# Attention block on one core: another order of the weight set-up, and the last half's sums, low parts and stores moved

## The chip, the cores and the metric

One core of a Trainium2 chip (trn2). The metric is the device time of one launch in microseconds; one profiled execution of the kernel, with its trace, stands beside it.

## The reference

The input x is 32 images of 256 channels and 32 x 32 positions, float32. With N = 1024 positions in an image:

```python
qkv = einsum('oc,bchw->bohw', w_in, x) + b_in      # w_in 768 x 256
q, k, v = split(qkv, 3, axis=1)
scores = einsum('bchw,bcHW->bhwHW', q, k) / sqrt(256)
attn = softmax(scores over all 1024 positions HW)
h = einsum('bhwHW,bcHW->bchw', attn, v)
out = einsum('oc,bchw->bohw', w_out, h) + b_out + x
```

## The kernel before

**Algebra.** The weights are folded once, at the start. `at` is w_q and w_k multiplied together, so that the scores of an image are x times `g`, with `g` = `at` x; `wv` is w_v and w_out multiplied together, so that the values come out already projected; `gq`, `cqk`, the last column of `wv` and `fb` carry the biases (`fb` is added to the residual). Every float32 operand of the large products is held as a high part (rounded) and a low part (what the rounding left), and each product runs in three passes: low-high, high-low, high-high (`PASSES`).

**Tiling.** An image is a batch. Its 1024 query positions are two halves of 512; its 1024 key positions are eight tiles of 128, two to a chunk. PSUM has four banks for projections and scores (`ring`), two for values (`pv`), and one each for the running maximum (`mx`) and its broadcast (`mb`).

**Who does what** in a half: TensorE makes scores into the ring (L624) and, a half later, values (L652); ScalarE copies the scores to SBUF (`take_scores`, L346), takes the exponentials (L355) and rounds them to high parts `e_hi` (L362); VectorE takes the running maximum over the eight tiles (`max_step_of`, L426), brings it to all partitions (`maximum_everywhere`, L564), subtracts it (L490), and divides by the sum (`divide`, L549: `quad_sum`, `gather_sum`, `invert`, `spread_rden`, then `scale_output` for each of two output blocks of 128 channels); GpSimd makes the low parts `e_lo` (`split_p`, L253), sums the exponentials over the key tiles (`sum_chunk` and `sum_pair`, L259 and L266), makes the low parts of x (L247) and adds the residual to the scaled output (`add_residual`, L271). SP loads x and stores the output in halves (`load`, `store`).

**The order** is written out by hand for each engine in its `batch` function. TensorE: scores of half 0, values of the former image's half 1, scores of half 1, values of half 0, projections of the next image. Batch 0 and batch 31 stand outside the loop, which runs two images to a turn.

**The start.** SP issues w_out, the q and k rows of w_in, x of image 0 in two parts, the v rows, then x of image 1; ScalarE's queue issues the two biases. Weight row t * 128 + p goes to partition p, 1 KB a row. TensorE (L680 to L711) transposes w_out, waits for the q and k rows and for the biases, then makes one-column products of the biases (28 passes), then `at`, then `wv`, and then projects. VectorE (L524 to L547) copies or splits each result.

**The end, last half of image 31.** GpSimd only sums: the low parts are made by VectorE (`split_p`, L496), between the subtractions and the division of the half before. TensorE makes the last values in the ring (`values(..., ring, tail=True)`, L732). VectorE then divides, scales both blocks and adds the residual itself (L594 to L600); SP stores the half in one transfer of 512 KB and waits for it (L243).

Of the kernel before, what the change touches and what calls it, by code (L numbers as in the profile page):

```python
# [24 lines left out]
F32 = mybir.dt.float32  # L25
F32R = mybir.dt.float32r
ALU = mybir.AluOpType
# [4 lines left out]
def attention_program(nc, x, w_in, b_in, w_out, b_out, out):  # L32
# [63 lines left out]
    w_in_v = w_in.rearrange("(t p) c -> p t c", p=P)  # L96
    w_out_v = w_out.rearrange("(t p) c -> p t c", p=P)
    b_in_v = b_in.rearrange("(t p) -> p t", p=P)
    b_out_v = b_out.rearrange("(t p) -> p t", p=P)

    with ExitStack() as ctx:
# [52 lines left out]
        w_cols = mx[:, 0:2 * CB + 1]  # L154
# [13 lines left out]
        w_cols_full = sem("w_cols_full")  # L168
        w_cols_ready = sem("w_cols_ready")
# [24 lines left out]
        e_lo_tail = sem("e_lo_tail")  # L194
# [17 lines left out]
        @block.sync  # L212
        def _(sp):
            def load(b):

                wait(sp, x_fb, CB * b)
                for th in range(HALVES):
                    part = slice(th * QH, (th + 1) * QH)
                    sp.dma_start(raw[:, :, part], x_v[b, :, :, part]).then_inc(x_loaded[th], 16)

            def store(b, j):
                sp.wait_ge(o_ready, HALVES * b + j + 1)
                sp.dma_start(out_v[b, :, :, j * QH:(j + 1) * QH], o[j][:]).then_inc(out_stored[j], 16)
# [4 lines left out]
            sp.dma_start(win[:, 2 * CB:, :], w_in_v[:, 2 * CB:, :]).then_inc(wv_loaded, 16)  # L228
# [90 lines left out]
        def _(act):  # L319
# [57 lines left out]
            for dst, src in ((bin_, b_in_v), (bout, b_out_v)):  # L377
                act.dma_start(dst[:], src, allow_slow_non_contiguous=True).then_inc(b_loaded, 16)
# [5 lines left out]
            act.wait_ge(w_cols_ready, 3)  # L384
# [40 lines left out]
        def _(dve):  # L425
# [38 lines left out]
            def quad_sum(h):  # L464

                dve.wait_ge(sum_step, SUMS * (h + 1))
                nc.vector.transpose(dsum_t[:], dsum[:]).then_inc(dsum_turned, 1)
                dve.wait_ge(dsum_turned, h + 1)
                nc.vector.reduce_sum(quads[:, 0, :], dsum_t[:], AX.X).then_inc(qsum_ready, 1)

# [25 lines left out]
            def split_p(h, j, c):  # L496
                part = slice(CHUNK * c, CHUNK * (c + 1))
                dve.wait_ge(e_hi, CHUNKS * h + c + 1)
                nc.vector.tensor_tensor(e["lo"][:, part, :], s[j][:, part, :], e["hi"][:, part, :].bitcast(F32),  # L499
                                        ALU.subtract).then_inc(e_lo_tail, 1)  # L500

# [20 lines left out]

            at_ps = ring[1][:].rearrange("p (t c) -> p t c", t=CB)  # L524
            dve.wait_ge(b_loaded, 16 * 2)
            nc.vector.tensor_tensor(bqbk[:], bin_[:, 0:CB], bin_[:, CB:2 * CB], ALU.mult).then_inc(bqbk_ready, 1)
            dve.wait_ge(wout_t_full, 1)
            nc.vector.tensor_copy(wout_t[:], ring[0][:].rearrange("p (t c) -> p t c", t=CB)).then_inc(wout_t_ready, 1)
            dve.wait_ge(w_cols_full, 1)
            nc.vector.tensor_copy(gq[:], w_cols[:, 0:CB]).then_inc(w_cols_ready, 1)  # L530
            nc.vector.tensor_copy(cqk[:], w_cols[:, 2 * CB:2 * CB + 1]).then_inc(w_cols_ready, 1)
            nc.vector.tensor_tensor(fb[:], w_cols[:, CB:2 * CB], bout[:], ALU.add).then_inc(w_cols_ready, 1)
# [3 lines left out]
            nc.vector.tensor_tensor(at["lo"][:], at_ps, at["hi"][:].bitcast(F32), ALU.subtract).then_inc(at_ready, 1)  # L536
            dve.wait_ge(wv_full, 1)
# [7 lines left out]
            dve.wait_ge(w_cols_ready, 3)  # L545
# [23 lines left out]
            def batch(b, par, first=False, last=False):  # L569
                h = HALVES * b  # L570
                if not first:
                    divide(b - 1, 0, range(SCALES))
                for kt in range(1, KT):
                    max_step_of(b, 0, kt)
                    if not first and kt <= CB:
                        divide(b - 1, 0, [SCALES + kt - 1])
                maximum_everywhere(h)
                for c in range(CHUNKS):
                    subtract_max(h, 0, c)
                if not first:  # L580
                    divide(b - 1, 1, range(DIVIDE))
                for kt in range(1, KT):
                    max_step_of(b, 1, kt)
                maximum_everywhere(h + 1)
                if last:
                    for c in range(CHUNKS - 1):
                        subtract_max(h + 1, 1, c)
                    split_p(h + 1, 1, 0)
                    subtract_max(h + 1, 1, CHUNKS - 1)
                    for c in range(1, CHUNKS):  # L590
                        split_p(h + 1, 1, c)
                        divide(b, 0, [c - 1])
# [3 lines left out]
                    dve.wait_ge(o_ready, HALVES * B - 1)  # L596
                    for ob in range(CB):
                        dve.wait_ge(o_scaled, CB * (h + 1) + ob + 1)
                        add = nc.vector.tensor_tensor(o[1][:, ob, :], o[1][:, ob, :], res[par][:, ob, QH:], ALU.add)
                    add.then_inc(o_ready, 1)  # L600
# [14 lines left out]
        def _(pe):  # L615
# [36 lines left out]
            def values(b, j, par, banks=pv, tail=False):  # L652

                h = HALVES * b + j
                for kt in range(KT):
                    if kt % CHUNK == 0:
                        c = kt // CHUNK
                        if tail:
                            pe.wait_ge(e_lo_tail, c + 1)
                        else:  # L660
                            pe.wait_ge(e_lo, CHUNKS * h + c + 1)
                    for ob in range(CB):
                        if kt == 0 and banks is pv:
                            wait(pe, o_scaled, CB * (h - 1) + ob + 1)
                        for i, (a, m_) in enumerate(PASSES):
                            last = nc.tensor.matmul(banks[ob][:], v[par][a][:, kt, ob * P:(ob + 1) * P], e[m_][:, kt, :],  # L666
# [20 lines left out]
            pe.wait_ge(qk_loaded, 16)  # L687
            pe.wait_ge(b_loaded, 16 * 2)

            for c in range(CB):  # L690
                weights(w_cols[:, c:c + 1], lambda t: wq(t, c), bk)
                weights(ring[2 + c][:, C:C + 1], lambda t: wk(t, c), bq)
            pe.wait_ge(bqbk_ready, 1)
            weights(w_cols[:, 2 * CB:2 * CB + 1], lambda t: ones[:], lambda t: bqbk[:, t:t + 1])
            pe.wait_ge(wout_t_ready, 1)
            for c in range(CB):
                last = weights(w_cols[:, CB + c:CB + c + 1], lambda t: wout_t[:, t, c * P:(c + 1) * P], bv)
            last.then_inc(w_cols_full, 1)
            for c in range(CB):
                last = weights(ring[1][:, c * C:(c + 1) * C], lambda t: wk(t, c), lambda t: win[:, t, :])  # L700
            last.then_inc(at_full, 1)
# [30 lines left out]
            values(B - 1, 1, 1, ring, tail=True)  # L732
# [21 lines left out]
```

## Time and profile before

| | us |
|---|---|
| median of 3 runs (lowest, highest) | 1814.24 (1814.12, 1814.78) |
| the profiled execution, its own time | 1813.84 |
| its span, first to last instruction | 1812.0 |
| TensorE matmuls busy | 1794.6 |
| GpSimd busy | 1442.5 |
| VectorE busy | 1386.0 |
| ScalarE busy | 1182.5 |

Times in the trace count from the span's start. The profiled execution's own time is 1.8 us over its span; both ends of the launch lie around it. PE is TensorE's matmuls, PEld its loads of weights, DVE VectorE, ACT ScalarE, POOL GpSimd, SP the engine whose queue issues most transfers (SPq). Matmuls are pipelined, so that the time of one runs on beside the next: the rate of a row of equal matmuls is read from their starts. L620 is the line in `product` (projections and scores), L666 the one in `values`, L675 the one in `weights` (the set-up). A float32 product of the set-up shows as two matmuls, called two passes here.

### The profile page before, as it was taken

How to read it: one execution, taken by the hardware profiler on the slowest of the kernel's cores; microseconds unless marked ns; L12 is line 12 of the kernel's file. 1: busy time of each engine (PE TensorE's matmuls, PEld its weight loads, DVE VectorE, ACT ScalarE, POOL GpSimd, SP SyncE). 2: the span in 40 equal slices, each digit the busy share in tenths (PEclk: the TensorE clock that was granted, in tenths of full speed). 3: DMA queues.
4: the chain of work that ended last, by engine and by line, in shares of the span. 5: the costliest groups of instructions: out<-in, count | busy, mean ns of one | idle time of the engine just before them, and what ended most of it. 6: DMA issues, size and time to landing. Idle time of an engine off the chain costs nothing.

```text
span 1812.0 us, 27846 instructions
## 1 busy us (share of the span) xinstructions
PE 1794.6 (99%) x8496; PEld 1493.6 (82%) x8496; DVE 1386.0 (76%) x2577; ACT 1182.5 (65%) x1793; POOL 1442.5 (80%) x644
## 2 busy tenths in 40 slices
PE   8999999999999999999999999999999999999997
PEld 7788888888888888888888888888888888888886
DVE  4777877778777787777787777877778777778778
ACT  4766666766766766666667676666666666665764
POOL 1887778977779777798777897777987778877777
PEclk9999999999999999999999999999999999999999
DMA  2011110011110111101111101111011110011100
GB/s 70 1 48 47 47 35 33 25 46 46 35 46 12 46 46 46 35 23 35 46 46 35 46 12 46 46 35 46 12 46 46 46 35 28 30 46 46 35 24 35
DMA packets 36961, 68.38 MB, mean 38 GB/s; under 512 B 3152, under 2 KB 4176, under 8 KB 36944
## 3 DMA queue, kind: packets, MB, share of 16 engines
q1 hardware_dynamic: 35888, 68.17, 10.8%
q8 instruction: 9, 0.15, 0.0%
q10 hardware_dynamic: 1056, 0.00, 0.0%
q14 instruction: 8, 0.07, 0.0%
HBM read 34.61 MB, written 33.55 MB: 38 GB/s over the span
## 4 chain that ended last, share of the span: by engine, by line
PE 96%; DVE 2%; POOL 1%; ACT 0%; DMA 0%; issue 0%; DVEq 0%; SPq 0%
PE ring L620 58%; PE pv L666 38%; POOL e_lo L256 1%; DVE e_lo L499 0%; PE ring L675 0%; DVE s L493 0%; DMA win<-in_L_conv_w_in 0%; PE mx L675 0%; ACT e_hi L367 0%; POOL x_lo L250 0%; POOL dsum L263 0%; DVE m L455 0%; DVE den L478 0%; DVE mb L461 0%; ACT g_hi L339 0%
## 5 line engine op out<-in xcount | busy, mean ns | idle before, releaser
L256 POOL TENSOR_TENSOR e_lo<-s,e_hi 128x1024 fp32r<-128x1024 f32 x252 | 599.3, 2411 | 332.2 <-ACT e_hi L367 332.2
L353 ACT ACTIVATE s<-ring,sk 128x512 f32<-128x512 f32 x512 | 352.7, 690 | 269.9 <-PE ring L620 269.8
L360 ACT ACTIVATE s<-s 128x1024 f32<-128x1024 f32 x256 | 271.0, 1059 | 254.7 <-DVE s L493 250.4
L666 PE MATMUL pv<-e_hi,v_lo 128*128 128x512 f32 x1008 | 398.7, 395 | 1.4 <-POOL e_lo L256 1.4
L666 PE MATMUL pv<-e_hi,v_hi 128*128 128x512 f32 x1008 | 398.2, 395 | 0.0
L666 PE MATMUL pv<-e_lo,v_hi 128*128 128x512 f32 x1008 | 398.0, 395 | 0.0
L436 DVE TENSOR_TENSOR mx<-mx,s 128x512 f32<-128x512 f32 x384 | 268.3, 699 | 122.2 <-ACT s L353 116.4
L263 POOL TENSOR_TENSOR dsum<-dsum,s 128x1024 f32<-128x1024 f32 x128 | 310.4, 2425 | 13.9
L620 PE MATMUL ring<-x_hi,g_lo 128*128 128x512 f32 x1024 | 316.2, 390 | 0.0
L620 PE MATMUL ring<-x_lo,g_hi 128*128 128x512 f32 x1024 | 315.7, 390 | 0.0
L620 PE MATMUL ring<-x_hi,g_hi 128*128 128x512 f32 x1024 | 315.5, 389 | 0.0
L493 DVE TENSOR_TENSOR s<-s,mb 128x1024 f32<-128x1024 f32 x256 | 295.5, 1215 | 2.2
L367 ACT CAST e_hi<-s 128x1024 fp32r<-128x1024 f32 x256 | 266.5, 1041 | 0.1
L666 PEld LDWEIGHTS pv<-e_hi,v_lo 128*128 128x128 f32 x1008 | 189.0, 188 | 47.3 <-POOL e_lo L256 1.8
L666 PEld LDWEIGHTS pv<-e_hi,v_hi 128*128 128x128 f32 x1008 | 188.9, 187 | 46.6
L666 PEld LDWEIGHTS pv<-e_lo,v_hi 128*128 128x128 f32 x1008 | 188.9, 187 | 45.8
L620 PEld LDWEIGHTS ring<-x_lo,g_hi 128*128 128x128 f32 x1024 | 192.2, 188 | 40.7
L620 PEld LDWEIGHTS ring<-x_hi,g_hi 128*128 128x128 f32 x1024 | 192.3, 188 | 40.4
L507 DVE SCALAR_TENSOR_TENSOR g_lo<-ring,gq,g_hi 128x512 fp32r<-128x512 f32 x128 | 96.1, 751 | 164.3 <-ACT g_hi L339 164.3
L620 PEld LDWEIGHTS ring<-x_hi,g_lo 128*128 128x128 f32 x1024 | 190.0, 188 | 38.4 <-DVE v_lo L511 0.2
L511 DVE TENSOR_TENSOR v_lo<-ring,v_hi 128x256 fp32r<-128x256 f32 x256 | 107.9, 422 | 69.3 <-ACT v_hi L344 66.6
L250 POOL TENSOR_TENSOR x_lo<-raw,x_hi 128x1024 fp32r<-128x1024 f32 x64 | 152.9, 2419 | 7.8 <-ACT x_hi L325 7.8
(75 smaller groups left out, 2411.8 us busy)
## 6 DMA issues: line engine op xcount, KB each, us to landing
raw<-in_x SPq DMA_DIRECT2D x64, 512.0 KB, 4.5
out<-o SPq DMA_DIRECT2D x64, 512.0 KB, 2.8
win<-in_L_conv_w_in SPq DMA_DIRECT2D x1, 512.0 KB, 5.7
wout<-in_L_conv_w_out SPq DMA_DIRECT2D x1, 256.0 KB, 3.3
win<-in_L_conv_w_in SPq DMA_DIRECT2D x1, 256.0 KB, 7.3
bin<-in_L_conv_b_in ACTq DMA_DIRECT2D x1, 3.0 KB, 3.9
bout<-in_L_conv_b_out ACTq DMA_DIRECT2D x1, 1.0 KB, 5.5
```

Of the source, the lines that this page charges most:

```text
L250: nc.gpsimd.tensor_tensor(xs["lo"][:, :, part], raw[:, :, part], xs["hi"][:, :, part].bitcast(F32), ALU.subtract).then_inc(x_lo, 1)
L256: nc.gpsimd.tensor_tensor(e["lo"][:, part, :], s[j][:, part, :], e["hi"][:, part, :].bitcast(F32), ALU.subtract).then_inc(e_lo, 1)
L263: nc.gpsimd.tensor_tensor(dsum2[:], a, s[j][:, CHUNK * c:CHUNK * (c + 1), :], ALU.add).then_inc(sum_step, 1)
L353: nc.scalar.activation(s[j][:, kt, :], ring[kt % RING][:], ACT.Identity, bias=sk[:, kt:kt + 1]).then_inc(scores_out, 1)
L360: nc.scalar.activation(s[j][:, part, :], s[j][:, part, :], ACT.Exp, scale=SCALE).then_inc(exp_done, 1)
L367: nc.scalar.copy(e["hi"][:, part, :], s[j][:, part, :]).then_inc(e_hi, 1)
L436: nc.vector.tensor_tensor(mx[:], mx[:], s[j][:, kt, :], ALU.max).then_inc(max_step, 1)
L493: nc.vector.tensor_tensor(part, part, mb[:].unsqueeze(1).broadcast_to([P, CHUNK, QH]), ALU.subtract).then_inc(sub_done, 1)
L507: nc.vector.scalar_tensor_tensor(out=g["lo"][:, i, part], in0=ring[t % RING][:], scalar=gq[:, i:i + 1], in1=g["hi"][:, i, part].bitcast(F3 ...
L511: nc.vector.tensor_tensor(v[par]["lo"][:, i, :], ring[t % RING][:, 0:C], v[par]["hi"][:, i, :].bitcast(F32), ALU.subtract).then_inc(proj_o ...
L620: last = nc.tensor.matmul(dst, stationary(a, cb), moving(m_, cb), start=(i == 0), stop=(i == len(steps) - 1))
L666: last = nc.tensor.matmul(banks[ob][:], v[par][a][:, kt, ob * P:(ob + 1) * P], e[m_][:, kt, :], start=(kt == 0 and i == 0), stop=(kt == KT ...
```

## The change

- **Start.** Weight row n * 256 + 2 p + t goes to partition p, so that each partition reads two neighbouring rows in one piece of 2 KB; the biases of w_in come in the same order, two elements in one piece; the transposes of w_out read every second column. TensorE makes `at` first, then `gq` and `cqk`, the bias column of `wv`, `wv`, and at last `fb`, which has a bank (`mb`) and semaphores of its own. VectorE follows the same order.
- **Last half.** GpSimd makes the low parts with the same `split_p` as in every other half, and no sums. VectorE makes four subtractions in a row, then the first half's division, then sums the eight tiles of exponentials in the PSUM bank of the maximum (`tail_sum_step`), then divides. TensorE goes tile by tile over the first three chunks, and block by block over the last one.
- **Output.** Each block of 128 channels is scaled, gets its residual and is stored by itself.

```diff
-    w_in_v = w_in.rearrange("(t p) c -> p t c", p=P)
+    w_in_v = w_in.rearrange("(n p t) c -> p n t c", p=P, t=CB)
-    b_in_v = b_in.rearrange("(t p) -> p t", p=P)
+    b_in_v = b_in.rearrange("(n p t) -> p n t", p=P, t=CB)
...
-        w_cols = mx[:, 0:2 * CB + 1]
+        w_cols = mx[:, 0:CB + 1]
+        f_cols = mb[:, 0:CB]
...
 # SP
-            sp.dma_start(win[:, 0:2 * CB, :], w_in_v[:, 0:2 * CB, :]).then_inc(qk_loaded, 16)
+            sp.dma_start(win[:, 0:2 * CB, :].rearrange("p (n t) c -> p n t c", t=CB),
+                         w_in_v[:, 0:2]).then_inc(qk_loaded, 16)
...
-            for b in (B - 2, B - 1):
-                for j in range(HALVES):
-                    store(b, j)
             for j in range(HALVES):
-                sp.wait_ge(out_stored[j], 16 * B)
+                store(B - 2, j)
+            store(B - 1, 0)
+            for ob in range(CB):
+                sp.wait_ge(o_tail, ob + 1)
+                sp.dma_start(out_v[B - 1, :, ob, QH:], o[1][:, ob, :]).then_inc(out_stored[1], 16)
+            sp.wait_ge(out_stored[0], 16 * B)
+            sp.wait_ge(out_stored[1], 16 * (B + 1))
 # GpSimd, batch
+                for c in range(CHUNKS):
+                    split_p(h + 1, 1, c)
                 if not last:
-                    for c in range(CHUNKS):
-                        split_p(h + 1, 1, c)
-                for c in range(1, CHUNKS):
-                    sum_chunk(h + 1, 1, c)
-                sum_pair(h + 1)
+                    for c in range(1, CHUNKS):
+                        sum_chunk(h + 1, 1, c)
+                    sum_pair(h + 1)
 # ScalarE, before keep_residual(0, 0)
-            act.wait_ge(w_cols_ready, 3)
+            act.wait_ge(fb_ready, 1)
 # VectorE
+            def tail_sum_step(h, kt):
+                dve.wait_ge(exp_done, CHUNKS * h + kt // CHUNK + 1)
+                if kt == 1:
+                    nc.vector.reduce_sum(mx[:], s[1][:, 0:2, :].rearrange("p k q -> p q k"),
+                                         AX.X).then_inc(sum_tail, 1)
+                else:
+                    dve.wait_ge(sum_tail, kt - 1)
+                    nc.vector.tensor_tensor(mx[:], mx[:], s[1][:, kt, :], ALU.add).then_inc(sum_tail, 1)
...
+            def finish_tail(b, par, ob):
+                h = HALVES * b + 1
+                dve.wait_ge(pv_tail, ob + 1)
+                dve.wait_ge(rb_ready, h + 1)
+                dve.wait_ge(out_stored[1], 16 * b)
+                nc.vector.tensor_tensor(o[1][:, ob, :], ring[ob][:], rb[:].rearrange("p b j -> p (b j)"),
+                                        ALU.mult).then_inc(o_scaled, 1)
+                dve.wait_ge(x_fb, CB * (b + 1))
+                dve.wait_ge(o_scaled, CB * h + ob + 1)
+                nc.vector.tensor_tensor(o[1][:, ob, :], o[1][:, ob, :], res[par][:, ob, QH:],
+                                        ALU.add).then_inc(o_tail, 1)
...
                 if last:
-                    for c in range(CHUNKS - 1):
+                    for c in range(CHUNKS):
                         subtract_max(h + 1, 1, c)
-                    split_p(h + 1, 1, 0)
-                    subtract_max(h + 1, 1, CHUNKS - 1)
-                    for c in range(1, CHUNKS):
-                        split_p(h + 1, 1, c)
-                        divide(b, 0, [c - 1])
-                    divide(b, 0, range(CHUNKS - 1, DIVIDE))
-                    divide(b, 1, range(DIVIDE), ring)
...
+                    divide(b, 0, range(DIVIDE))
+                    for kt in range(1, KT):
+                        tail_sum_step(h + 1, kt)
+                    quad_sum(h + 1, tail=True)
+                    gather_sum(h + 1)
+                    invert(h + 1)
+                    spread_rden(h + 1)
                     for ob in range(CB):
...
+                        finish_tail(b, par, ob)
 # TensorE
+            def values_tail(b, par):
...
+                for c in range(CHUNKS - 1):
+                    pe.wait_ge(e_lo, CHUNKS * (HALVES * b + 1) + c + 1)
+                    for kt in range(CHUNK * c, CHUNK * (c + 1)):
+                        for ob in range(CB):
+                            last = pair(kt, ob)
+                    last.then_inc(pv_done, 1)
+                pe.wait_ge(e_lo, CHUNKS * (HALVES * b + 2))
+                for ob in range(CB):
+                    for kt in range(KT - CHUNK, KT):
+                        last = pair(kt, ob)
+                    last.then_inc(pv_tail, 1)
...
-                                               wout[:, ob, t * P:(t + 1) * P], ident[:])
+                                               wout[:, ob, t:C:CB], ident[:])
             last.then_inc(wout_t_full, 1)
             pe.wait_ge(qk_loaded, 16)
-            pe.wait_ge(b_loaded, 16 * 2)
-            for c in range(CB):
-                weights(w_cols[:, c:c + 1], lambda t: wq(t, c), bk)
-                weights(ring[2 + c][:, C:C + 1], lambda t: wk(t, c), bq)
-            pe.wait_ge(bqbk_ready, 1)
-            weights(w_cols[:, 2 * CB:2 * CB + 1], lambda t: ones[:], lambda t: bqbk[:, t:t + 1])
-            pe.wait_ge(wout_t_ready, 1)
-            for c in range(CB):
-                last = weights(w_cols[:, CB + c:CB + c + 1], lambda t: wout_t[:, t, c * P:(c + 1) * P], bv)
-            last.then_inc(w_cols_full, 1)
             for c in range(CB):
                 last = weights(ring[1][:, c * C:(c + 1) * C], lambda t: wk(t, c), lambda t: win[:, t, :])
             last.then_inc(at_full, 1)
+            pe.wait_ge(b_loaded, 16 * 2)
+            for c in range(CB):
+                weights(w_cols[:, c:c + 1], lambda t: wq(t, c), bk)
+            pe.wait_ge(bqbk_ready, 1)
+            weights(w_cols[:, CB:CB + 1], lambda t: ones[:], lambda t: bqbk[:, t:t + 1]).then_inc(w_cols_full, 1)
+            for c in range(CB):
+                weights(ring[2 + c][:, C:C + 1], lambda t: wk(t, c), bq)
+            pe.wait_ge(wout_t_ready, 1)
             pe.wait_ge(wv_loaded, 16)
             for c in range(CB):
                 last = weights(ring[2 + c][:, 0:C], lambda t: wv_in(t, c), lambda t: wout_t[:, t, :])
             last.then_inc(wv_full, 1)
+            for c in range(CB):
+                last = weights(f_cols[:, c:c + 1], lambda t: wout_t[:, t, c * P:(c + 1) * P], bv)
+            last.then_inc(f_cols_full, 1)
```

## Rows read from the trace of the kernel before

**Rows 1.** The page, chain that ended last: share of the span by engine.

```profile
PE 96%; DVE 2%; POOL 1%; ACT 0%; DMA 0%; issue 0%; DVEq 0%; SPq 0%
```

**Rows 2.** The chain in order of time, one batch of the loop: start, us, what.

```profile
1624.11 22.32 PE ring L620 x120
1646.44 11.20 PE pv L666 x48
1657.64 10.92 PE ring L620 x48
```

**Rows 3.** Timeline of TensorE, first 20 us: start, us, engine, line, what [idle before].

```profile
4.09 1.12 PE L684 MATMUL ring<-ident,wout 128*128 128x128 f32 x4 [4.09 <-DMA wout<-in_L_conv_w_out]
6.96 1.01 PE L675 MATMUL mx<-bin,win 128*128 128x1 f32 x4 [1.75 <-DMA win<-in_L_conv_w_in]
...
11.25 1.84 PE L675 MATMUL mx<-bin,wout_t 128*128 128x1 f32 x8
12.95 3.62 PE L675 MATMUL ring<-win 128*128 128x256 f32 x8
16.41 1.89 PE L675 MATMUL ring<-wout_t,win 128*128 128x256 f32 x8
18.09 0.73 PE L620 MATMUL ring<-x_hi,at_lo 128*128 128x512 f32 x2
```

**Rows 4.** Stretches of the start: busy us of PE, PEld, DVE, ACT, POOL; PEclk, DMA, GB/s.

```profile
4.00:5.30 1.30, 1.12 (x4) 0.72 (x4) 0.00 (x0) 0.00 (x0) 0.00 (x0) 1.00 0.87 209
5.30:6.90 1.60, 0.00 (x0) 0.00 (x0) 0.14 (x2) 0.00 (x0) 0.00 (x0) 1.00 0.89 304
6.90:9.00 2.10, 2.04 (x10) 2.04 (x10) 0.62 (x2) 0.84 (x1) 0.00 (x0) 1.00 1.03 394
```

**Rows 5.** Timeline of all engines, first 20 us: the halves of x and of `at`.

```profile
9.29 4.65 POOL L250 TENSOR_TENSOR x_lo<-raw,x_hi 128x1024 fp32r<-128x1024 f32 x2 [7.80 <-ACT x_hi L325]
...
9.54 1.04 ACT L325 CAST x_hi<-raw 128x1024 fp32r<-128x1024 f32 x1 [0.33 <-DMA raw<-in_x]
...
16.61 0.69 DVE L534 CAST at_hi<-ring 128x512 fp32r<-128x512 f32 x1 [3.19 <-PE ring L675]
17.34 0.69 DVE L536 TENSOR_TENSOR at_lo<-ring,at_hi 128x512 fp32r<-128x512 f32 x1
```

**Rows 6.** Timeline of VectorE, last 44 us.

```profile
1767.60 0.70 DVE L467 STREAM_TRANSPOSE dsum_t<-dsum 128x512 f32<-128x512 f32 x1
...
1771.77 1.29 DVE L520 TENSOR_TENSOR o<-pv,rb 128x512 f32<-128x512 f32 x2
1772.98 1.28 DVE L432 TENSOR_REDUCE mx<-s 128x512 f32<-128x1024 f32 x1
...
1780.59 0.70 DVE L436 TENSOR_TENSOR mx<-mx,s 128x512 f32<-128x512 f32 x1 [0.66 <-ACT s L353]
1781.33 0.72 DVE L441 STREAM_TRANSPOSE mx_t<-mx 128x512 f32<-128x512 f32 x1
...
1785.18 3.48 DVE L493 TENSOR_TENSOR s<-s,mb 128x1024 f32<-128x1024 f32 x3
...
1807.49 1.28 DVE L599 TENSOR_TENSOR o<-o,res 128x512 f32<-128x512 f32 x2
```

**Rows 7.** Timeline of GpSimd, ScalarE and TensorE, last 44 us.

```profile
1767.53 9.52 POOL L256 TENSOR_TENSOR e_lo<-s,e_hi 128x1024 fp32r<-128x1024 f32 x4 [9.62 <-ACT e_hi L367]
...
1786.93 1.30 POOL L269 TENSOR_TENSOR dsum<-dsum 128x512 f32<-128x512 f32 x1
...
1792.27 6.55 POOL L263 TENSOR_TENSOR dsum<-dsum,s 128x1024 f32<-128x1024 f32 x2
...
1787.53 1.05 ACT L367 CAST e_hi<-s 128x1024 fp32r<-128x1024 f32 x1
...
1790.88 0.39 PE L666 MATMUL ring<-e_hi,v_lo 128*128 128x512 f32 x1
```

**Rows 8.** Waits of SP's queue: who waited for whom, us in total, times, longest.

```profile
SPq L243 <- DMA out<-o: 2.4, 1, 2.4
```

More of the change, by code:

```diff
@@ L168, in attention_program @@
         w_cols_full = sem("w_cols_full")
+        f_cols_full = sem("f_cols_full")
+        fb_ready = sem("fb_ready")
         w_cols_ready = sem("w_cols_ready")
@@ L193, in attention_program @@
         e_lo = sem("e_lo")
-        e_lo_tail = sem("e_lo_tail")
+        pv_tail = sem("pv_tail")
+        sum_tail = sem("sum_tail")
+        o_tail = sem("o_tail")
         pv_done = sem("pv_done")
@@ L225, in _ @@
             sp.dma_start(wout[:], w_out_v).then_inc(wout_loaded, 16)
-            sp.dma_start(win[:, 0:2 * CB, :], w_in_v[:, 0:2 * CB, :]).then_inc(qk_loaded, 16)
+            sp.dma_start(win[:, 0:2 * CB, :].rearrange("p (n t) c -> p n t c", t=CB),
+                         w_in_v[:, 0:2]).then_inc(qk_loaded, 16)
             load(0)
-            sp.dma_start(win[:, 2 * CB:, :], w_in_v[:, 2 * CB:, :]).then_inc(wv_loaded, 16)
+            sp.dma_start(win[:, 2 * CB:, :].rearrange("p (n t) c -> p n t c", t=CB),
+                         w_in_v[:, 2:]).then_inc(wv_loaded, 16)
             load(1)
@@ L374, in exponentials @@
                         round_p(h, j, c - 1)
-            for dst, src in ((bin_, b_in_v), (bout, b_out_v)):
-                act.dma_start(dst[:], src, allow_slow_non_contiguous=True).then_inc(b_loaded, 16)
+            for dst, src in ((bin_[:].rearrange("p (n t) -> p n t", t=CB), b_in_v), (bout[:], b_out_v)):
+                act.dma_start(dst, src, allow_slow_non_contiguous=True).then_inc(b_loaded, 16)
             for th in range(HALVES):
@@ L462, in spread_max, with quad_sum @@
                                     m[:].unsqueeze(2).broadcast_to([P, QB, SQ])).then_inc(mb_ready, 1)
-            def quad_sum(h):
-                dve.wait_ge(sum_step, SUMS * (h + 1))
-                nc.vector.transpose(dsum_t[:], dsum[:]).then_inc(dsum_turned, 1)
+            def quad_sum(h, tail=False):
+                if tail:
+                    dve.wait_ge(sum_tail, KT - 1)
+                else:
+                    dve.wait_ge(sum_step, SUMS * (h + 1))
+                nc.vector.transpose(dsum_t[:], mx[:] if tail else dsum[:]).then_inc(dsum_turned, 1)
                 dve.wait_ge(dsum_turned, h + 1)
                 nc.vector.reduce_sum(quads[:, 0, :], dsum_t[:], AX.X).then_inc(qsum_ready, 1)
+            def tail_sum_step(h, kt):
[3 more added lines that the diff above has]
+                                         AX.X).then_inc(sum_tail, 1)
+                else:
+                    dve.wait_ge(sum_tail, kt - 1)
+                    nc.vector.tensor_tensor(mx[:], mx[:], s[1][:, kt, :], ALU.add).then_inc(sum_tail, 1)
             def gather_sum(h):
@@ L494, in subtract_max @@
                                         ALU.subtract).then_inc(sub_done, 1)
[L496 to L500, printed above, removed]
             def split_proj(b, par, t):
@@ L521, in scale_output @@
                                         ALU.mult).then_inc(o_scaled, 1)
+            def finish_tail(b, par, ob):
[9 more added lines that the diff above has]
+                                        ALU.add).then_inc(o_tail, 1)
             at_ps = ring[1][:].rearrange("p (t c) -> p t c", t=CB)
+            dve.wait_ge(wout_t_full, 1)
+            nc.vector.tensor_copy(wout_t[:], ring[0][:].rearrange("p (t c) -> p t c", t=CB)).then_inc(wout_t_ready, 1)
             dve.wait_ge(b_loaded, 16 * 2)
             nc.vector.tensor_tensor(bqbk[:], bin_[:, 0:CB], bin_[:, CB:2 * CB], ALU.mult).then_inc(bqbk_ready, 1)
[L527 to L532, printed above, removed]
             dve.wait_ge(at_full, 1)
@@ L536, in _ @@
             nc.vector.tensor_tensor(at["lo"][:], at_ps, at["hi"][:].bitcast(F32), ALU.subtract).then_inc(at_ready, 1)
+            dve.wait_ge(w_cols_full, 1)
+            nc.vector.tensor_copy(gq[:], w_cols[:, 0:CB]).then_inc(w_cols_ready, 1)
+            nc.vector.tensor_copy(cqk[:], w_cols[:, CB:CB + 1]).then_inc(w_cols_ready, 1)
             dve.wait_ge(wv_full, 1)
@@ L544, in _ @@
                                         wv["hi"][:, cb, 0:C + 1].bitcast(F32), ALU.subtract).then_inc(wv_ready, 1)
-            dve.wait_ge(w_cols_ready, 3)
+            dve.wait_ge(w_cols_ready, 2)
+            dve.wait_ge(f_cols_full, 1)
+            nc.vector.tensor_tensor(fb[:], f_cols, bout[:], ALU.add).then_inc(fb_ready, 1)
             for t in range(PROJ):
@@ L650, in project, with pair, values @@
                 last.then_inc(ring_full, 1)
-            def values(b, j, par, banks=pv, tail=False):
+            def values_tail(b, par):
+                def pair(kt, ob):
+                    for i, (a, m_) in enumerate(PASSES):
+                        last = nc.tensor.matmul(ring[ob][:], v[par][a][:, kt, ob * P:(ob + 1) * P], e[m_][:, kt, :],
+                                                start=(kt == 0 and i == 0),
+                                                stop=(kt == KT - 1 and i == len(PASSES) - 1))
+                    return last
+                for c in range(CHUNKS - 1):
[9 more added lines that the diff above has]
+                    last.then_inc(pv_tail, 1)
+            def values(b, j, par):
                 h = HALVES * b + j
@@ L657, in values @@
                         c = kt // CHUNK
[L658 to L661, printed above, removed]
+                        pe.wait_ge(e_lo, CHUNKS * h + c + 1)
                     for ob in range(CB):
-                        if kt == 0 and banks is pv:
+                        if kt == 0:
                             wait(pe, o_scaled, CB * (h - 1) + ob + 1)
                         for i, (a, m_) in enumerate(PASSES):
-                            last = nc.tensor.matmul(banks[ob][:], v[par][a][:, kt, ob * P:(ob + 1) * P], e[m_][:, kt, :],
+                            last = nc.tensor.matmul(pv[ob][:], v[par][a][:, kt, ob * P:(ob + 1) * P], e[m_][:, kt, :],
                                                     start=(kt == 0 and i == 0),
@@ L684, in _ @@
                     last = nc.tensor.transpose(ring[0][:, t * C + ob * P:t * C + (ob + 1) * P],
-                                               wout[:, ob, t * P:(t + 1) * P], ident[:])
+                                               wout[:, ob, t:C:CB], ident[:])
             last.then_inc(wout_t_full, 1)
             pe.wait_ge(qk_loaded, 16)
+            for c in range(CB):
+                last = weights(ring[1][:, c * C:(c + 1) * C], lambda t: wk(t, c), lambda t: win[:, t, :])
+            last.then_inc(at_full, 1)
             pe.wait_ge(b_loaded, 16 * 2)
@@ L691, in _ @@
                 weights(w_cols[:, c:c + 1], lambda t: wq(t, c), bk)
+            pe.wait_ge(bqbk_ready, 1)
+            weights(w_cols[:, CB:CB + 1], lambda t: ones[:], lambda t: bqbk[:, t:t + 1]).then_inc(w_cols_full, 1)
+            for c in range(CB):
                 weights(ring[2 + c][:, C:C + 1], lambda t: wk(t, c), bq)
-            pe.wait_ge(bqbk_ready, 1)
-            weights(w_cols[:, 2 * CB:2 * CB + 1], lambda t: ones[:], lambda t: bqbk[:, t:t + 1])
             pe.wait_ge(wout_t_ready, 1)
-            for c in range(CB):
-                last = weights(w_cols[:, CB + c:CB + c + 1], lambda t: wout_t[:, t, c * P:(c + 1) * P], bv)
-            last.then_inc(w_cols_full, 1)
-            for c in range(CB):
-                last = weights(ring[1][:, c * C:(c + 1) * C], lambda t: wk(t, c), lambda t: win[:, t, :])
-            last.then_inc(at_full, 1)
             pe.wait_ge(wv_loaded, 16)
@@ L731, in _ @@
             pe.wait_ge(scores_out, SCORES * B)
-            values(B - 1, 1, 1, ring, tail=True)
+            values_tail(B - 1, 1)
 INPUTS = ["x", "L0_conv_w_in", "L0_conv_b_in", "L0_conv_w_out", "L0_conv_b_out"]
```

4 lines of the change are left out of this document (removed).

## The prediction

> **What bounds the kernel now.** I read the chain that ended last first, by engine and then piece by piece. TensorE holds 96% of it [rows 1], and in the loop its pieces join without a gap: projections and scores, then values, 120 and 48 products at a time [rows 2]. The reader is to see that nothing done to another engine inside the loop can show in the time, so the change counts only where it touches the two ends: the set-up before the first projection at 18.09, and what follows the last scores. The diff leaves the batches between as they were.
>
> **The set-up, by the timeline of TensorE** [rows 3]. The transposes of w_out run from 4.09. VectorE's two halves of `at`, which the projections also need, are done at 18.03 [rows 5], just as TensorE is free.
>
> **Two-KB rows.** While q and k come in as rows of 1 KB among the tiny pieces of the biases, the stretches show 209 and 304 GB/s; the next one, with x in rows of 2 KB and w_v's start, shows 394 [rows 4]. w_out has landed at 4.09; 524 KB at 394 GB/s need 1.33 us, which gives 5.42, and the bias pieces, half as many for b_in, share those queues. I take 5.5 for the start of `at`. The bounds are 5.2, where the transposes end (4.09 plus 1.12) [rows 3], and 6.96, no gain. I stay near the early end because the 394 row is the nearest one with such rows. The Trainium skill (DMA: Bandwidth & Descriptors, Specifications) puts the least size for full rate at 512 bytes; by that the rows of 1 KB were at full rate already and the sum would use 6.96. The rows above disagree, unless the tiny pieces alone did it.
>
> **The new order.** `at` now comes first, at 5.5, and at the low clock as before: 3.46 us, to 8.96. Then come 20 one-column passes (q columns, the bias product, k columns), `wv`, and 8 one-column passes for fb. What they cost depends on the clock at 8.96. The likeliest course copies the trace: it rises as `at` ends, as it did at 16.41. For a one-column pass at the high clock there is no row; the bounds are 0.214 (unchanged) and 0.107 (half, as the 256-column passes do), and I take half. So 20 x 0.107 = 2.14, `wv` 1.68, 8 x 0.107 = 0.86: the first projection could start at 8.96 + 4.68 = 13.64 instead of 18.09, **4.45 us earlier**. Nothing else is late by then: the halves of `at` take 18.03 - 16.41 = 1.62 after `at` and are ready at 10.6; GpSimd's low parts of x were done at 13.94 (9.29 + 4.65) [rows 5], the first of the two half-way, and can only come earlier as x queues behind shorter transfers; the second is wanted by the seventh projection, over 5 us on. w_v is wanted at 8.96 + 2.14 = 11.10, and x, queued ahead of it, was in before 9.6 even with the old rows. On VectorE the w_out copy moves ahead of the bias product and gq, cqk behind `at`; each is awaited later than it ends. fb moves behind `wv`; ScalarE wants it only after the twelve projections. The transposes now read every second column. No row has such an operand; bounded by nothing and by their own 1.12 doubled, they would end at 6.3, 0.8 past 5.5. I take nothing, since the same number of columns passes through.
>
> **The last half, on VectorE** [rows 6]. Its chain sets the end today: the last half's subtractions start at 1785.18 and the last addition ends at 1807.49 + 1.28 = 1808.77. The four low parts, the sums' tree and the rest of the first half's division all lie on it. New: four subtractions at 1.16 (3.48 over 3) reach 1789.8. The first half's division costs 4.17 (1767.60 to 1771.77) and its two scalings 1.21 (to 1772.98): 1795.2. The sum in PSUM is a reduction over two score tiles, then six additions; their shapes are those of the maximum, so 1.28 plus a handshake of 0.04, and 0.74 each (1780.59 to 1781.33): 1.32 + 4.44 gives 1800.9. The second division, 4.17, gives 1805.1. Per output block a multiplication and an addition follow; the addition waits for its own multiplication (0.74, as in the maximum), the next multiplication does not (0.61, half of 1.21): the first block is out at 1805.1 + 0.74 + 0.68 = 1806.5, the second at 1807.9. That is **0.9 us** less than 1808.77: the sums take 5.8 us of VectorE where the low parts left.
>
> **GpSimd and TensorE beside it** [rows 7]. The first part of the last half is rounded at 1788.58 (1787.53 + 1.05) and GpSimd's sums of the first half end at 1788.23. Four low parts cost 9.52 in a row, so they are ready at 1791.0, 1793.4, 1795.8 and 1798.2. TensorE is free for the last values at 1790.88 and needs 11.20 for 48 products [rows 2], 2.8 a chunk: it never starves by much and ends near 1802.3, with 2.8 us to spare before VectorE's 1805.1. If GpSimd slows beside VectorE as its sums do today (6.55 for two, 3.3 each), the last part is ready at 1801.9 and TensorE ends at 1804.7, still in time. Behind the low parts on GpSimd waits the residual of the first half: it ends near 1800.6, so its store leaves SP's queue before the last two.
>
> **The output by block.** SP waits 2.4 us for the last store, 512 KB [rows 8]. Now the last one moves 256 KB, the other block's being 1.4 us ahead. 262 KB less at 394 GB/s are **0.67 us**; bounds 0 (a fixed wait) and 1.2 (half of 2.4). The extra issue on SP lies between the two blocks.
>
> **Sum.** 4.45 + 0.9 + 0.67 = 6.0 us off the profiled execution's 1813.84, which gives 1807.8. That execution lies 0.4 below the median of the runs shown; off the median it is 1808.2, my forecast. A measurement of this kernel tells about 0.2% (3.6 us) from no change: faster begins below 1810.6, slower above 1817.9.
>
> **Rivals.** *The clock rises late (a).* The trace has one rise, and it came when the eight passes of `at` were almost over; a little later, and the one-column passes follow at 1.2 GHz, the kind of work through which the clock stayed low for 6 us [rows 3]. Then 20 x 0.214 = 4.28, `wv` 3.46, fb 1.71: projections at 5.5 + 3.46 + 9.45 = 18.41, 0.3 later than before, while the end still gives 1.6. If the rise comes in `wv`, up to half of 5.2 us is given back. Times: 1810.4 to 1813.0, likeliest 1812.5. For it: the rise came only as the eight passes ended, with nothing to spare. Against it: `at` is the same work at the same rate as before. The Trainium skill (TensorE: Matmul & The Clock Gate, part 1) says that the number of products run before the rise differs between runs of one kernel, 6, 11 or 14 there; the times shown here, 1813.84 to 1814.78, leave room for that.
> *The clock is still low in the projections (b), the slower side.* Same place, and each microsecond of projections at 1.2 GHz costs 0.5. From 1813.0 it takes 2.5 us of them to be slower than 1814.24; 3.4 us give 1814.7; for slower by 0.2% it would take 9.8, for which no row speaks.
> *The 2-KB rows bring nothing (c).* `at` starts at 6.96: 1808.2 + 1.46 = 1809.7. For it: the tiny pieces alone may have made the 209 and 304; against it: they are half as many for b_in.
> *One-column passes don't speed up (d)*, being bound by the load of the weights: 28 x 0.107 = 3.0 come back, 1811.2. The load of weights fills 0.214 per pass now; against it, all rows at the two clocks scale.
> *The end brings nothing*, because VectorE stays its bound: 1809.8, which is inside the forecast's own range.
>
> **How the numbers follow.** Forecast 0.52 (its own range 1806.8 to 1809.8: `at` from 5.2 to 6.2, the end 0.6 to 2.1 us); (a) 0.22; (b) 0.08; (c) 0.10; (d) 0.08. Faster: the forecast and most of (c), 0.60. Slower: the far end of (b), 0.02. Same: 0.38. The range runs from 1806.6 to 1813.2, which leaves out (b), the upper edge of (a) and a little below.
>
> **What would show it.** Right: `at` begins near 5.5 with passes of 0.43; the one-column passes after it come every 0.107; the first projection starts near 13.6; the loop's pieces keep 22.32, 11.20, 10.92 and 11.20; VectorE's last addition ends 22.7 us after the last half's first subtraction, not 23.6, and SP's last wait is nearer 1.7 than 2.4. Wrong: one-column passes at 0.214 behind `at` and `wv` at 0.43 (late clock); the first `at` pass at 6.9 (rows); TensorE's last product later than VectorE's second reciprocal (GpSimd too slow); any change in the loop.

## The result, and the profile after

The changed kernel takes 1812.07 us (median of 22 runs) against 1814.73 for the kernel before in as many runs: ratio 0.9984, 95% interval 0.9978 to 0.9990. That is 2.7 us, clear of zero but less than the 0.2% that the prediction took as the bound of no change. The medians hide the main thing: the kernel before lies between 1814.12 and 1815.65, the changed one between 1808.83 and 1815.02, in groups. Six runs lie at 1808.8 to 1809.5; seven at 1811.5 to 1812.7, all with a mean granted clock of 0.997; five at 1812.5 to 1813.4 with 0.999; four at 1814.3 to 1815.0. The mean granted clock is TensorE's over the whole span. The profile taken with the result is of a run at 1809.07, thus of the best group.

Its TensorE, first 20 us (columns as in [rows 3]):

```profile
3.77 1.13 PE L728 MATMUL ring<-ident,wout 128*128 128x128 f32 x4 [3.77 <-DMA wout<-in_L_conv_w_out]
6.00 3.78 PE L719 MATMUL ring<-win 128*128 128x256 f32 x8 [1.10 <-DMA win<-in_L_conv_w_in]
9.57 1.12 PE L719 MATMUL mx<-bin,win 128*128 128x1 f32 x8
...
11.89 1.97 PE L719 MATMUL ring<-wout_t,win 128*128 128x256 f32 x8
13.70 0.95 PE L719 MATMUL mb<-bin,wout_t 128*128 128x1 f32 x8
14.51 0.71 PE L646 MATMUL ring<-x_hi,at_lo 128*128 128x512 f32 x2
...
16.93 0.63 PE L646 MATMUL ring<-x_hi,at_hi 128*128 128x512 f32 x2
```

This is the course that the prediction took as the likeliest: `at` at the low clock (3.57 us from 6.00), then 20 one-column passes in 2.32 (the first still slow, the rest 0.112 apart), `wv` in 1.81, and the first projection at 14.51, 3.58 earlier than in [rows 3]. The loop is as it was, in the chain in order of time:

```profile
1620.55 22.32 PE ring L646 x120
1642.87 11.20 PE pv L710 x48
1654.07 10.92 PE ring L646 x48
```

The pieces are those of [rows 2], 3.57 earlier. The end, VectorE, GpSimd and TensorE, against [rows 6, 7], then SP's last wait against [rows 8]:

```profile
1781.62 4.62 DVE L516 TENSOR_TENSOR s<-s,mb 128x1024 f32<-128x1024 f32 x4
...
1791.54 1.27 DVE L488 TENSOR_REDUCE mx<-s 128x512 f32<-128x1024 f32 x1
1792.91 4.72 DVE L492 TENSOR_TENSOR mx<-mx,s 128x512 f32<-128x512 f32 x6
1797.67 0.72 DVE L480 STREAM_TRANSPOSE dsum_t<-mx 128x512 f32<-128x512 f32 x1
...
1804.05 0.69 DVE L549 TENSOR_TENSOR o<-o,res 128x512 f32<-128x512 f32 x1
...
1785.10 9.51 POOL L266 TENSOR_TENSOR e_lo<-s,e_hi 128x1024 fp32r<-128x1024 f32 x4 [0.42 <-ACT e_hi L377]
...
1798.72 0.39 PE L682 MATMUL ring<-e_hi,v_hi 128*128 128x512 f32 x1
```

```profile
SPq L253 <- DMA out<-o: 1.7, 1, 1.7
```

From the first subtraction to the last addition VectorE takes 23.12 us (1781.62 to 1804.74) instead of 23.59, and SP's last wait is 0.7 shorter. 3.58 + 0.47 + 0.7 make the 4.7 by which the span fell (1812.0 to 1807.3). So this one run gained at both ends. What did the sixteen runs outside its group lose?

### The profile page after: what moved, and what is told of

It is laid out like the page before. It is cut to its first block, busy times and chain, and to the rows that moved or that the text cites. A ratio compares the mean times of both kernels' runs of the same rounds, so it can differ in the third digit from the quotient of the medians.

```text
span 1807.3 us, 27853 instructions
## 1 busy us (share of the span) xinstructions
PE 1791.7 (99%) x8496; PEld 1490.9 (82%) x8496; DVE 1384.6 (77%) x2580; ACT 1184.0 (66%) x1793; POOL 1441.1 (80%) x644
## 4 chain that ended last, share of the span: by engine, by line
PE 96%; DVE 2%; POOL 1%; ACT 0%; issue 0%; DMA 0%; SPq 0%; DVEq 0%
PE ring L646 58%; PE pv L710 38%; POOL e_lo L266 1%; PE ring L719 0%; DVE s L516 0%; DMA win<-in_L_conv_w_in 0%; DVE mx L492 0%; ACT e_hi L377 0%; POOL x_lo L260 0%; POOL dsum L273 0%; DVE m L465 0%; DVE den L501 0%; ACT g_hi L349 0%; DVE mb L471 0%; DVE mx_t L451 0%
## 5 line engine op out<-in xcount | busy, mean ns | idle before, releaser
L266 POOL TENSOR_TENSOR e_lo<-s,e_hi 128x1024 fp32r<-128x1024 f32 x256 | 609.0, 2416 | 329.2 <-ACT e_hi L377 329.2
L273 POOL TENSOR_TENSOR dsum<-dsum,s 128x1024 f32<-128x1024 f32 x126 | 303.9, 2412 | 13.6
```

What stands on the lines that cost most here:

```text
L266: nc.gpsimd.tensor_tensor(e["lo"][:, part, :], s[j][:, part, :], e["hi"][:, part, :].bitcast(F32), ALU.subtract).then_inc(e_lo, 1)
L273: nc.gpsimd.tensor_tensor(dsum2[:], a, s[j][:, CHUNK * c:CHUNK * (c + 1), :], ALU.add).then_inc(sum_step, 1)
```

## The experiments

Three theories could explain the groups: (1) the clock rises at different points of the new set-up; (2) the new end varies; (3) the arrival of the weights varies. The kernel before ran beside each set of experiments, at medians of 1814.71, 1814.73 and 1814.32.

**tail_alone**: the kernel before with the change's last half and stores only.

```diff
+ values_tail, tail_sum_step, finish_tail, GpSimd's split_p in the last half, two stores
  set-up as before
```

> The kernel before with the change's last half and stores by block, its set-up as before. Theory 1 (the runs of the changed kernel lie 6 us apart because the clock rises at different points of the new set-up): the end gives a steady gain, 0.5 us on VectorE and 0.7 us at the last store, so about 1.2 us below the kernel before, near 1813.5, with runs no more than about 1.7 us apart, as the kernel before. Theory 2 (the spread comes from the new end, where GpSimd, VectorE and two stores now meet): runs several us apart here.

1813.27 us (1812.60 to 1813.88, 11 runs), ratio 0.9992 (0.9983 to 1.0001): 1.4 below, no wider than before. Theory 2 falls; the end is a steady gain, though its size is at the edge of what the interval can tell from none.

**rows_alone**: the 2-KB rows in the old order.

```diff
-    w_in_v = w_in.rearrange("(t p) c -> p t c", p=P)
+    w_in_v = w_in.rearrange("(n p t) c -> p n t c", p=P, t=CB)
```

> The kernel before with the 2-KB rows alone (weights, bias of w_in, and the strided transposes), in the old order. Theory 1: the q and k weights land 0.9 to 1.0 us earlier and everything after shifts by that: about 1.0 us below the kernel before, 1813.7, and runs no further apart than before. Theory 3 (the spread comes from the arrival of the weights in the new pieces): runs several us apart here.

1813.95 us (1813.36 to 1815.21, 11 runs), ratio 0.9997 (0.9988 to 1.0006). The size is unclear by its interval. In its trace TensorE's first pass starts at 6.59 against 6.96, now behind the biases and not the weights, and the first projection at 17.61 against 18.09: the old order can use only 0.5 of what the rows bring. As TensorE didn't wait for the weights here, these narrow runs alone don't settle theory 3. The changed kernel's own traces do: `at` starts at 6.00 in the profile above and at 5.70 and 6.39 in the two below, and the earliest of these is not the fastest run. So in these three the arrival of the weights explains at most 0.7 us, of a spread of 6.

**head_alone**: rows and new order, the old end.

```diff
+ 2-KB rows; at first, then gq, cqk, wv, fb
  last half and store as before
```

> The kernel before with the change's set-up (order and 2-KB rows), its last half as before. Theory 1: the runs of the changed kernel, 1.2 us later: from about 1810 to 1816.2, several us apart, median near 1813.3. Theory 2: runs about 1.5 us apart, near 1811.2, since the set-up's gain of 3.6 us seen in the profile would be steady.

1814.28 us (1812.85 to 1816.39, 11 runs), ratio 0.9998 (0.9989 to 1.0007): a spread of 3.5 us, so the set-up brings it, and the median gains next to nothing. No run of the best group, due near 1810.4 with the old end (1.4 later, by tail_alone), is among the eleven. Its profile is of a run at 1816.28: `wv` takes 3.56 us (13.91 to 17.47) and the first projection starts at 19.03, later than before.

**after_again1, after_again2**: the changed kernel twice more, unedited.

> The changed kernel once more, for a profile of another execution. Theory 1: where its own time is near 1809, the clock rises at the end of at; near 1812, it comes later or doesn't stay; near 1814.5, it rises only in the projections. In each case the last half and the loop are the same to 0.1 us and the difference in time is that of the first projection's start and of the passes before the rise.

> The changed kernel a third time, for another profile: as for the second.

The first took 1815.15 us. Its TensorE at the start:

```profile
6.39 3.78 PE L719 MATMUL ring<-win 128*128 128x256 f32 x8 [1.64 <-DMA win<-in_L_conv_w_in]
9.97 1.71 PE L719 MATMUL mx<-bin,win 128*128 128x1 f32 x8
...
14.10 3.76 PE L719 MATMUL ring<-wout_t,win 128*128 128x256 f32 x8
...
19.22 1.20 PE L646 MATMUL ring<-x_hi,at_lo 128*128 128x512 f32 x2
...
21.92 0.82 PE L646 MATMUL ring<-x_hi,at_lo 128*128 128x512 f32 x2
22.58 0.63 PE L646 MATMUL ring<-x_lo,at_hi 128*128 128x512 f32 x2
23.05 0.63 PE L646 MATMUL ring<-x_hi,at_hi 128*128 128x512 f32 x2
```

The same instructions as in the best run; now `wv` takes 3.55 us (14.10 to 17.65), the projections start at 19.22 and run at half rate until about 22.3. That is rival (b); the four slowest of the 22 runs, with its mean clock of 0.998 and nearly its time, are put down to it. The second took 1811.77; its stretches (columns as in [rows 4]: `at`, one-column passes, `wv` and fb, projections, projections):

```profile
5.70:9.28 3.58, 3.58 (x9) 2.83 (x10) 0.16 (x1) 1.34 (x2) 0.52 (x1) 1.00 0.90 327
9.28:11.48 2.20, 2.20 (x21) 2.20 (x20) 1.51 (x4) 0.76 (x1) 2.20 (x2) 1.00 0.00 0
11.48:15.32 3.84, 3.84 (x18) 3.45 (x18) 1.32 (x4) 0.00 (x0) 1.95 (x1) 0.67 0.00 0
15.32:19.70 4.38, 4.38 (x12) 3.45 (x12) 0.91 (x3) 0.69 (x1) 0.00 (x0) 0.51 0.00 0
19.70:23.00 3.30, 3.30 (x27) 3.21 (x26) 1.61 (x4) 2.19 (x7) 0.00 (x0) 1.00 0.00 0
```

VectorE's end is 22.41 us in both later profiles, from the first subtraction to the start of the last addition, against 22.43 in the best run (1781.62 to 1804.05).

**wide_first**: the changed kernel, `wv` right behind `at`, all 28 one-column passes after both.

```diff
  last.then_inc(at_full, 1)
+ wv_in x wout_t (wv), then wk x bq, wq x bk, ones x bqbk, wout_t x bv
```

> The changed kernel with the sixteen 256-column passes together, at and then wv, and all 28 one-column passes behind them. Theory 1: the clock rises during those sixteen passes in nearly every run; if it does so after 3.9 us as in the profile of the changed kernel, TensorE is free for the first projection near 6.0 + 3.6 + 1.7 + 28 x 0.112 = 14.4, or up to 1.3 us later or earlier, and the time is 1808.5 to 1810.5 in nearly all runs, median near 1809.3. Theories 2 and 3: the same runs as the changed kernel, 1809 to 1815.

1810.57 us (1809.39 to 1813.59, 11 runs), ratio 0.9979 (0.9970 to 0.9988). The late runs near 1814.5 are gone, as theory 1 has it, but the median is 1.3 over what was expected: two runs near 1813.6 with a mean clock of 0.997 and several near 1811 remain. Its 28 one-column passes stand in one stretch. In its profile, of a run at 1809.63, they ran at the high clock and no fall followed:

```profile
12.13 0.95 PE L719 MATMUL ring<-bin,win 128*128 128x1 f32 x8
...
15.18 0.70 PE L646 MATMUL ring<-x_hi,at_lo 128*128 128x512 f32 x2
15.72 0.63 PE L646 MATMUL ring<-x_lo,at_hi 128*128 128x512 f32 x2
```

**warm_first**: unread products ahead of `at`, the transposes behind it.

```diff
+ for _ in range(6):
+     nc.tensor.matmul(pv[0][:, 0:C], blank[:, 0:P], blank[:], start=True, stop=True)
  pe.wait_ge(qk_loaded, 16)
  ... at, then the transposes of w_out ...
```

> The changed kernel with six 256-column float32 products of a constant, whose result nobody reads, put on TensorE ahead of at, from about 1 us until the q and k weights land, and the transposes of w_out moved behind at. Theory 1 (the clock's rise decides the set-up): the clock has risen by the time at begins or soon after; at takes about 1.8 instead of 3.6 us, every one-column pass 0.112, wv 1.7, so the first projection starts near 13.1 instead of 14.5 to 19 and the time is 1807.3 to 1808.5 in nearly all runs. If the clock has nothing to do with it (theories 2 and 3): the runs of the changed kernel, 1809 to 1815, or later by what the added products push at back.

1811.54 us (1807.75 to 1814.98, 11 runs), ratio 0.9981 (0.9972 to 0.9990): the expectation missed, as only three runs lie below 1808.6. In its profile (1811.36) `at` does run fast, 6.11 to 7.94, and then, in the stretches from the bias columns to the end of `wv`, in TensorE's row for the bias product and in VectorE's row for what it waits on:

```profile
8.41:12.70 4.29, 2.50 (x23) 2.42 (x21) 3.90 (x6) 1.28 (x2) 3.97 (x2) 0.95 0.08 32
12.70:16.00 3.30, 3.30 (x10) 2.69 (x11) 0.00 (x0) 0.00 (x0) 0.68 (x1) 0.54 0.00 0
```

```profile
11.15 0.61 PE L722 MATMUL mx<-bqbk,ones 128*128 128x1 f32 x4 [1.78 <-DVE bqbk L560]
```

```profile
9.22 1.87 DVE L560 TENSOR_TENSOR bqbk<-bin 128x2 f32<-128x2 f32 x1
```

The rise was early, but one-column passes and a wait of 1.78 us, which the edit itself made, were followed by a fall, and `wv` took 3.3 us at 0.54. Which of the two mattered this run doesn't show. Theory 1 is too narrow: the fall must be counted as well as the rise.

**spread** and **spread_warm**: one-column passes in short stretches between wide ones; the second also with the unread products, the transposes behind `at`, and the bias product ahead of the copy of w_out.

```diff
+ wq x bk (8 passes), wv, wk x bq and ones x bqbk (12 passes), projections 0 to 3,
+ wout_t x bv (8 passes), projections 4 to 11
```

> The changed kernel with the one-column passes in short stretches alone: the order of the experiment before, without the unread products and with the transposes of w_out first, as in the change. If both the late rise and the second fall cost time: the fall is gone, the rise stays at chance, so the group of runs near 1812 with a mean clock of 0.997 goes, while runs of 1812 to 1814 with a late rise stay; median 1809.5 to 1811. If the fall alone matters: nearly all runs near 1809.

> The experiment with six unread products ahead of at, whose clock rose at 5.5 us, fell again at 12.3 after the one-column passes and a wait, and rose at 15.7, with two things changed: the bias product ahead of the copy of w_out on VectorE, so that TensorE doesn't wait for it, and the one-column passes in short stretches between wide ones (8 before wv, 12 behind it, the 8 of fb behind the fourth projection). If the clock's fall in the one-column stretch is what is left of the spread: the clock stays up, the first projection starts near 12.2 to 13.0, and the time is 1807.0 to 1808.6 in nearly all runs, median near 1807.7. If the fall came from something else (the wait, or the unread products' end): runs up to 1812 or more as there.

spread: 1810.23 us (1808.87 to 1811.46, 8 runs), ratio 0.9975 (0.9965 to 0.9986). No run has a mean clock of 0.997, so the long fall is gone; two groups are left, near 1809.2 and 1811.2, and the late runs came out earlier than the 1812 to 1814 expected. The profile is of a late one (1811.07, clock 0.999): `wv` takes 3.43 us (11.01 to 14.44), and what follows is fast, so the rise came late. The other three late runs read 0.998, as the profile of warm_first does with its shorter fall: which of the two they had is open.

spread_warm: **1808.49 us** (1808.23 to 1809.00, 6 runs), ratio 0.9967 (0.9955 to 0.9979), a little over the expected median of 1807.7. Its TensorE:

```profile
1.20 5.23 PE L730 MATMUL pv<-blank 128*128 128x256 f32 x12 [1.20 <-DVE blank L555]
6.27 1.89 PE L723 MATMUL ring<-win 128*128 128x256 f32 x8
...
8.46 0.95 PE L723 MATMUL mx<-bin,win 128*128 128x1 f32 x8
10.01 1.97 PE L723 MATMUL ring<-wout_t,win 128*128 128x256 f32 x8 [0.60 <-DMA win<-in_L_conv_w_in]
...
13.07 0.71 PE L650 MATMUL ring<-x_hi,at_lo 128*128 128x512 f32 x2
```

`at` and `wv` both take under 2 us, and the first projection starts at 13.07; fb's passes come later and cost 0.8. In this profile the clock rose early and didn't fall, and the six runs are only 0.8 us apart. It has the lowest median of all. It beats the kernel before, which ran beside it; the changed kernel didn't, and there only the ratios, 0.9967 against 0.9984, speak.

**one_store**: tail_alone with one transfer for the last half.

```diff
-    sp.wait_ge(o_tail, ob + 1)
-    sp.dma_start(out_v[B - 1, :, ob, QH:], o[1][:, ob, :]).then_inc(out_stored[1], 16)
+ sp.wait_ge(o_tail, CB)
+ sp.dma_start(out_v[B - 1, :, :, QH:], o[1][:]).then_inc(out_stored[1], 16)
```

> The kernel of the experiment with the last half alone, but its output stored in one transfer of 512 KB after both blocks, as before. If the store by block is worth the 0.7 us that SP's last wait shows: 0.7 us slower than that experiment's 1813.27, near 1814.0. If the last store's wait is a fixed one and the gain came from VectorE: no slower.

1814.24 us (1813.07 to 1815.27, 11 runs), ratio 0.9998 (0.9989 to 1.0008): 1.0 over tail_alone, and SP's last wait is back at 2.4 us. By the medians the gain of the end is mostly the store's, and about 0.5, VectorE's share, remains. The two intervals overlap; the rows, 0.7 at the store and 0.47 on VectorE, are the better measure.

## Why the prediction came out as it did

The median lies inside the range, but it is rival (a)'s time and not the forecast's 1808.2, and most runs near it took a course that no rival had. That the middle of such a mixture fell inside the range is luck. The step that failed is "The likeliest course copies the trace: it rises as `at` ends". It did so, and stayed up, in a run at 1809.07; by the groups that holds for six runs of 22. Rival (b), given 0.08, is the four slowest, three of them below the old median: the end's gain covered its loss, as (b) worked out. The rise in `wv` of rival (a), given 0.22, shows in the trace of spread; for the five runs at 1812.5 to 1813.4 of the changed kernel it is argued, as none of them was profiled. The group near 1812 is one that no rival had: the clock rises and falls again. The prediction asked only when it rises. Why a rise stays in one run and not in another is open: 20 one-column passes were followed by a fall in one profile of the changed kernel and by none in another, and the 28 of wide_first by none.

One stretch of one trace was read as a rule. In [rows 3] `at` and `wv` stand side by side, behind all one-column passes. The two together take 5.14 us there, and 5.06, 5.40 and 5.76 in the profiles of rows_alone, one_store and tail_alone, which have the same order: in all four the rise came within them and no fall followed, so these kernels are narrow. The new order puts 20 one-column passes between them; head_alone shows the price, a median gain of 0.4 instead of 3.6.

The Trainium skill (TensorE: Matmul & The Clock Gate, part 1) has the number of products before the rise differ between runs of one kernel. The trace agrees: the same program had run `at` alone before the rise in one profile, and `at`, 28 one-column passes, `wv` and three microseconds of projections in another. The prediction cited this for rival (a) and gave it too little weight.

The terms. 2-KB rows: `at` starts at 6.00, and at 5.70 and 6.39 in the other two profiles, not at 5.5; the term was 0.96, 1.26 and 0.57 and not 1.46. The stretch before the profiled `at` (columns as in [rows 4]) shows why:

```profile
4.00:6.00 2.00, 0.90 (x4) 0.50 (x3) 0.69 (x1) 0.00 (x0) 0.00 (x0) 1.00 0.81 223
```

With 2-KB rows it moved 223 GB/s, hardly more than the 211 of the kernel before, with 1-KB rows, in the same two microseconds, and far from the 394 on which the term was built. So the size of the rows doesn't set the rate there. The Trainium skill (DMA: Bandwidth & Descriptors, Specifications) puts the least size for full rate at 512 bytes; the trace agrees in that 1 KB and 2 KB did alike. What the start of `at` did gain began earlier: w_out, whose rows are unchanged, landed at 3.77 and not 4.09. That the fewer pieces of the biases did this is argued, not shown.

One-column passes at the high clock: 0.112 apart, taken as 0.107; rival (d) falls. So even with the clock's rise as forecast, the set-up of the best run gave 3.58 of the 4.45: 0.5 is missing at the start of `at`, the rest in passes a little slower than taken (`at` 3.57 for 3.46, the one-column passes 2.32 for 2.14, `wv` 1.81 for 1.68).

VectorE's end: 0.47 of 0.9. The six additions took 4.76 (1792.91 to 1797.67) and not 4.44, which is 0.3 of the difference. The prediction read the step of 0.74 from a maximum and the transpose behind it [rows 6]. Two maxima in a row, of the kernel before, show another step:

```profile
1774.37 1.50 DVE L436 TENSOR_TENSOR mx<-mx,s 128x512 f32<-128x512 f32 x2
```

Two of 0.70 each take 1.50, so that the second starts 0.80 behind the first; five such steps and one of 0.74 are 4.74. Store by block: 0.7 in SP's wait, taken as 0.67. GpSimd's low parts (9.51) and TensorE's spare time held: TensorE's last product ends at 1799.1, VectorE's second division at 1801.76. The loop held.

Two sums of the prediction don't hold as written. Its own range for the forecast starts at 1806.8, but its terms (`at` from 5.2, the end at most 2.1) reach only 1807.4. And its range of 1806.6 to 1813.2 is said to leave out the upper edge of rival (a), 1813.0, which lies inside.

## What to carry to other kernels

Where a short phase decides, look at what the engine does on either side of a change of clock, and count its fall as well as its rise: thin products between wide ones can cost more than they take. Here, thin products in short stretches between wide work left two groups, and wide work while the engine waits for its first data, tried alone and with a wait that the edit made, left a spread of 7 us; both together gave runs 0.8 us apart. Ask for the spread of a set of runs and for profiles from more than one group before reading a cause from the best one.

## What the runs showed of the hardware that was not expected

The granted clock fell without a pause of TensorE, after 2.2 us of one-column passes and a part of `wv`, in one profile of three of the same program. And a product of two elements a partition on VectorE, 0.16 us elsewhere (6.17 in the profile after), took 1.87 us in warm_first, from 9.22 to 11.09, while GpSimd was making the low parts of x. GpSimd's two operations there run from 8.73 to 13.38, so that the first ends near 11.06, an estimate, just as the product does. Copies of one or two elements out of PSUM took 0.16 and 0.15 beside the same work (11.18 and 11.25 in the profile after). That the product waited for GpSimd's first operation is argued from these times alone.
